# A recurrent and expert kernel: paced transfers, down weights in pieces, gating inside the second attention half, side rows two and two

## The edit

Every part in the order of the diff. The down weights (5 MB) come in four parts, each when a quarter of the first half's weights are picked, the last behind the first slots. GpSimd's scatters and gathers wait for steps and heads, so that they are spread. Plain recurrent steps have two filler matmuls in the second place for one. The pieces that end an attention half are reordered, and the experts' first turn and first product are put into the end of the first half. The shared expert's down product runs before the second half, and VectorE copies it to where the routed rows are added. Gating runs per four tiles of tokens inside the second half: SiLU is y (1 + tanh(y/2)) / 2, ScalarE takes the tanh and VectorE three operations (`output_part`). VectorE takes the four side rows of a pair as two, then attention's operations, then two. Not shown: a semaphore of its own for the gate weights, and the operations on `edge` moved to the first half.

```diff
-            sp.wait_ge(weights_done, 2 * 128)
-            sp.dma_start(down1[:, :, :], w_down.rearrange("p (k n) -> p k n", n=P)).then_inc(experts_loaded, 16)
+            def load_down(c):
+
+                sp.wait_ge(weights_done, (8 * c + 8) * TOPK1)
+                for k in (10 * c, E1 // 4 + 10 * c):
+                    sp.dma_start(down1[:, k:k + 10, :], w_down[:, k * P:(k + 10) * P].rearrange("p (k n) -> p k n", n=P)) \
+                        .then_inc(experts_loaded, 16)
+
+            for c in range(3):
+                load_down(c)
...
+            load_down(3)
...
             for n in range(NT):
+                if n >= 4:
+                    pool.wait_ge(rnn_ready, n * 6 // 5 - 2)
...
+                    if n and k % 2 == 0:
+                        pool.wait_ge(tr_done, (n * TOPK1 + k) // 2 - 3)
...
                     pool.wait_ge(acc1_used, i - 15)
+                    if i % 4 == 2:
+                        pool.wait_ge(tr_done, 2 * (HB * PAIRS + (i - 16) // 4) + 1)
...
+            def gate_y1(m):
+
+                act.wait_ge(acc1_used, m * 32)
+                act.wait_ge(y1_done, m)
+                nc.scalar.activation(th_y.rearrange("p (n d) -> p n d", d=P), xn_tok[:, bass.ds(m * 4 - 4, 4), :],
+                                     ACT.Tanh, scale=0.5).then_inc(y1_silu, 1)
...
+                        elif j == 2 and x and not first:
+                            gate_y1(b - HB)
...
-                for p in (b0 * PAIRS + HB * PAIRS - 2, b0 * PAIRS + HB * PAIRS - 1):
-                    ctx_out(p, True)
+                ctx_out((b0 + HB) * PAIRS - 2, True)
+                if x == 0:
+                    xT_out(0, 0)
+                    nc.scalar.activation(ln_std[:, 0:1], ln_std[:, 0:1], ACT.Silu)
+                ctx_out((b0 + HB) * PAIRS - 1, True)
...
-            for g in range(NG):
-                act.wait_ge(y1_ready, g + 1)
-                nc.scalar.activation(xn_tok[:, 4 * g:4 * g + 4, :], xn_tok[:, 4 * g:4 * g + 4, :], ACT.Silu) \
-                    .then_inc(y1_silu, 1)
+            gate_y1(NG)
...
                 if late:
                     late()
                 else:
-                    keep_warm(1)
+                    keep_warm(2)
...
                 it = i * 2 + u
-                up1(it, 0)
+                if rest:
+                    up1(it, 0)
...
+            def attend_half(b0, x):
+                pe.wait_ge(w_split, x + 1)
+                qk_mm(b0, 0, b0 * PAIRS, x)
+                v_mm_(b0, 0, b0 * PAIRS, x, False)
+                attend(b0, x, True)
+                with pe.Fori(b0 + 1, b0 + HB) as b:
+                    attend(b, x, False)
+                p = (b0 + HB) * PAIRS
+                turn_probs(2 * p - 1, p - 1, 1, True)
+                turn_ctx(p - 2, p + 1 + x)
+                if x == 0:
+                    pe.wait_ge(qk_ready, p + 1)
+                    turn_slots(0, 0, 0)
+                values(2 * p - 2, p - 1, PAIRS - 1, 0, x, True)
+                values(2 * p - 1, p - 1, PAIRS - 1, 1, x, True)
+                project(p - 2, PAIRS - 2, None)
+                if x == 0:
+                    pe.wait_ge(gate_loaded, 16)
+                    pe.wait_ge(table_loaded, 32)
+                    for h in range(2):
+                        pe.reg_load(next_word[h], words[0:1, h:h + 1])
+                    up1(0, 0)
+                turn_ctx(p - 1, p + 1 + x)
+                project(p - 1, PAIRS - 1, None)
+
+            attend_half(0, 0)
+
+
+            pe.wait_ge(v_ready, HB * PAIRS + 1)
+            pe.wait_ge(ctxT_ready, HB * PAIRS)
+            turn_slots(0, 0, 1)
+            expert_turn(0, 0, False)
+            pe.wait_ge(experts_loaded, 16 * 8)
+            pe.wait_ge(o_evicted, HB)
+            expert_turn(0, 1)
...
+            def shared_down_mm(g):
+
+                pe.wait_ge(shared_ready, g + 1)
+                if g >= 2:
+                    pe.wait_ge(y1_filled, g - 1)
+                for s in range(4):
+                    n = 4 * g + s
+                    last = nc.tensor.matmul(ps_t[g % 2][:, P * s:P * s + P], hsT[0:F1, P * n:P * n + P], sd_w[:, :],
+                                            start=True, stop=True)
+                last.then_inc(shared_y, 1)
+
+            for h in range(2):
+                pe.wait_ge(y_out[h], NBODY + 1)
             for g in range(NG):
                 if g >= 2:
                     pe.wait_ge(shared_ready, g - 1)
                 nc.tensor.matmul(ps_y[0:F1, g % 2, :], sg_w[:, :], xnT[:, 512 * g:512 * g + 512],
                                  start=True, stop=True).then_inc(shared_mm, 1)
+                if g:
+                    shared_down_mm(g - 1)
+            shared_down_mm(NG - 1)
             pe.wait_ge(shared_ready, NG)
             for h in range(2):
                 pe.wait_ge(y_stored[h], 16 * (NBODY + 1))
                 pe.wait_ge(xT_ready[h], NBODY + 1)
                 pe.wait_ge(y_out[h], NBODY + 1)
+            pe.wait_ge(y1_filled, NG)
             attend_half(HB, 1)
 
-            pe.wait_ge(o_evicted, B)
-            for g in range(NG):
-                if g >= 2:
-                    pe.wait_ge(y1_ready, g - 1)
-                for s in range(4):
-                    n = 4 * g + s
-                    last = nc.tensor.matmul(ps_y[:, g % 2, P * s:P * s + P], hsT[0:F1, P * n:P * n + P], sd_w[:, :],
-                                            start=True, stop=True)
-                last.then_inc(shared_y, 1)
...
+                if k:
+                    dve.wait_ge(acc1_used, m * 32 + t4 * 8 + k)
+                V.scalar_tensor_tensor(out=xn_tok[:, n, :], in0=row, scalar=w8[:, n, k:k + 1],
+                                       in1=xn_tok[:, n, :], op0=ALU.mult, op1=ALU.add).then_inc(acc1_used, 1)
+
+            def output_part(m, k):
+
+                q = bass.ds(m * 4 - 4, 4)
+                th = th_y.rearrange("p (n d) -> p n d", d=P)
                 if k == 0:
-                    V.tensor_scalar(xn_tok[:, n, :], row, w8[:, n, 0:1], None, ALU.mult).then_inc(acc1_used, 1)
+                    dve.wait_ge(y1_silu, m)
+                    V.scalar_tensor_tensor(out=th, in0=th, scalar=1.0, in1=xn_tok[:, q, :],
+                                           op0=ALU.add, op1=ALU.mult).then_inc(y1_part, 1)
+                elif k == 1:
+                    dve.wait_ge(y1_part, m * 2 - 1)
+                    V.tensor_tensor(th, th, att[:, q, :], ALU.mult).then_inc(y1_part, 1)
                 else:
-                    dve.wait_ge(acc1_used, m * 32 + t4 * 8 + k)
-                    V.scalar_tensor_tensor(out=xn_tok[:, n, :], in0=row, scalar=w8[:, n, k:k + 1],
-                                           in1=xn_tok[:, n, :], op0=ALU.mult, op1=ALU.add).then_inc(acc1_used, 1)
+                    dve.wait_ge(y1_part, m * 2)
+                    V.scalar_tensor_tensor(out=x_tok[:, q, :], in0=th, scalar=0.5, in1=x_tok[:, q, :],
+                                           op0=ALU.mult, op1=ALU.add).then_inc(y1_done, 1)
...
-                    for k in range(4):
-                        if x == 0:
-                            weights_of(b * 4 + j // 2, j % 2 * 4 + k)
-                        else:
-                            add_row(b - HB, j // 2, j % 2 * 4 + k)
+                    def rows_of(ks):
+                        for k in ks:
+                            if x == 0:
+                                weights_of(b * 4 + j // 2, j % 2 * 4 + k)
+                            else:
+                                add_row(b - HB, j // 2, j % 2 * 4 + k)
+
+                    rows_of((0, 1))
                     probs_out(p * 2, not (first and j == 0))
                     qk_low(p + 1, (j + 1) % PAIRS, x)
                     if j == PAIRS - 2:
                         inputs_low(b + 1, x)
                     values_out(p + 1, (j + 1) % PAIRS, x, not (first and j == 0))
+                    rows_of((2, 3))
                     if j == 1 and not first:
                         output_out(b - 1)
+                    if x and not first and 3 <= j <= 5:
+                        output_part(b - HB, j - 3)
...
+            for g in range(NG):
+                dve.wait_ge(shared_y, g + 1)
+                V.tensor_copy(xn_tok[:, 4 * g:4 * g + 4, :], ps_t[g % 2][:, :].rearrange("p (n d) -> p n d", d=P)) \
+                    .then_inc(y1_filled, 1)
+            dve.wait_ge(y1_filled, NG)
+            dve.sem_inc(y1_done, 1)
             attend_half(HB, 1)
-
-            for g in range(NG):
-                q = slice(4 * g, 4 * g + 4)
-                dve.wait_ge(shared_y, g + 1)
-                dve.wait_ge(acc1_used, 32 * g + 32)
-                V.tensor_tensor(xn_tok[:, q, :], xn_tok[:, q, :],
-                                ps_y[:, g % 2, :].rearrange("p (n d) -> p n d", d=P), ALU.add).then_inc(y1_ready, 1)
-            for g in range(NG):
-                q = slice(4 * g, 4 * g + 4)
-                dve.wait_ge(y1_silu, g + 1)
```

(42 more changed lines are left out.)

## What the kernel has to compute

```python
x = L0_attn_x                                   # (16, 256, 128)
xn = _layernorm(x)
s = _L0_attn_ref(xn, ...)   # 256 steps in a row: an SSM state (64) and a GRU state (128), gated and projected
g = _silu(_L0_ffn_ref(xn, ...))                 # 8 experts of 512, top 2, limited capacity
x = x + s * g
xn = _layernorm(x)
s = _L1_attn_ref(xn, ...)   # 16 heads of 64: softmax(q k^T / 8) v, then the output projection
# _L1_ffn_ref: 160 experts of 64, top 8, and a shared one
h1w = silu(einsum('th,eih->eti', x, w_gate)) * combine.T[:, :, None]
routed = einsum('eti,ehi->th', h1w, w_down)
shared = silu(x @ w_gate_shared.T) @ w_down_shared.T
g = _silu(routed + shared)
x = x + s * g
```

## Baseline

| | |
|---|---|
| time, median of 3 executions | 1907.59 us (1901.44 to 1910.12) |
| the profiled execution's time, and its span | 1911.39 us, 1909.6 us |
| busy, share of the span | TensorE 93%, VectorE 65%, ScalarE 46%, GpSimd 37% |
| chain that ended last | TensorE 82%, VectorE 8%, ScalarE 4%, DMA 2% |
| 1000 to 1250 us, first attention half | TensorE clock 1.00 of full speed |
| 1300 to 1500 us, experts | TensorE busy 100%, clock 1.00 |
| 1600 to 1700 us, second attention half | TensorE busy 99.0 of 100 us, clock 1.00 |
| 1880 to 1909.6 us, tail | TensorE busy 15.0 of 29.6 us, clock 0.50 |

### Its profile

How to read it: one execution, slowest core, us unless ns; L and a number is a source line. 1 busy time by engine, 2 the same in 40 slices (tenths; PEclk the granted TensorE clock), 3 DMA queues, 4 the chain that set the end, 5 groups by cost and what they waited for, 6 DMA issues and landing times.

```text
span 1909.6 us, 49399 instructions
## 1 busy us (share of the span) xinstructions
PE 1774.2 (93%) x14357; PEld 1596.6 (84%) x14358; DVE 1247.3 (65%) x4519; ACT 886.3 (46%) x2900; POOL 711.6 (37%) x774
## 2 busy tenths in 40 slices
PE   4879999999999999577999999989999999999996
PEld 2558899999999777454999999979999799999996
DVE  5355444444445554575888888856666588888885
ACT  2212344444444222330566666645555565666663
POOL 1057000000000887301667777700000377776650
PEclk9879999999999999885999999989999999999996
DMA  9701011111100110120111111146666411111111
GB/s 373 298 34 52 20 39 38 33 38 38 38 22 29 32 30 22 50 124 10 50 47 51 49 52 51 51 171 198 197 197 197 118 52 50 50 48 47 47 40 44
DMA packets 153500, 149.33 MB, mean 78 GB/s; under 512 B 16932, under 2 KB 134375, under 8 KB 153063
## 3 DMA queue, kind: packets, MB, share of 16 engines
q1 hardware_dynamic: 130820, 100.98, 16.2%
q0 software_dynamic: 21760, 46.18, 7.8%
q10 hardware_dynamic: 866, 1.51, 0.3%
HBM read 70.95 MB, written 77.66 MB: 78 GB/s over the span
## 4 chain that ended last, share of the span: by engine, by line
PE 82%; DVE 8%; ACT 4%; issue 3%; DMA 2%; DVEq 0%; SPq 0%; POOL 0%; ACTq 0%; POOLq 0%
PE ps_t L1002 9%; PE ps_y L795 7%; PE ps_up L978 6%; PE ps_y L991 5%; PE ps_y L853 5%; PE ps_up L844 4%; PE ps_up L1102 4%; PE ps_t L1119 4%; PE ps_rec L946 4%; PE ps_rec L808 3%; PE ps_rec L810 3%; PE ps_t L813 3%; PE ps_t L811 3%; PE ps_rec L969 3%; PE ps_t L1020 2%
## 5 line engine op out<-in xcount | busy, mean ns | idle before, releaser
L527 POOL DMA_INDIRECT rows_g<-ys_dram,slot x256 | 245.8, 960 | 367.4 <-DMA ys_dram<-slots_y 266.6
L679 ACT ACTIVATE probs<-ps_up,negmax 128x256 f32<-128x256 f32 x512 | 241.4, 486 | 270.2 <-DVE negmax L1525 270.2
L517 POOL DMA_INDIRECT xs_dram<-xn_tok,slot x256 | 249.6, 975 | 195.8 <-DVE slot L1427 95.4
L1002 PE MATMUL ps_t<-v_sb,probsT 128*128 128x64 f32 x2048 | 258.5, 269 | 2.0 <-DVE ctx_sb L1508 0.6
L1002 PEld LDWEIGHTS ps_t<-v_sb,probsT 128*128 128x128 f32 x2048 | 249.2, 192 | 5.5 <-issue 5.3
L1305 DVE SCALAR_TENSOR_TENSOR mixn<-ps_rec,cols_sb,th_r 128x16 f32<-128x16 f32 x256 | 59.8, 234 | 229.0 <-PE ps_rec L810 128.5
L795 PE MATMUL ps_y<-zeros 128*128 128x512 bf16 x656 | 198.9, 382 | 0.0
L1525 DVE TENSOR_REDUCE negmax<-ps_up 128x2 f32<-128x512 f32 x256 | 164.6, 685 | 30.3 <-PE ps_up L978 30.3
L991 PE MATMUL ps_y<-misc,probs 128*128 128x128 f32 x1024 | 162.2, 281 | 0.8 <-ACT probs L679 0.5
L572 ACT ACTIVATE th_r<-ps_rec 128x16 f32<-128x16 f32 x256 | 46.5, 182 | 210.5 <-PE ps_rec L808 210.4
L799 PEld LDWEIGHTS ps_rec<-gin,misc 128*128 128x128 f32 x514 | 97.7, 190 | 46.4 <-DVE slot_to L1293 13.8
(11 more groups left out here) (244 smaller groups left out, 4517.3 us busy)
## 6 DMA issues: line engine op xcount, KB each, us to landing
xs_dram<-zeros SPq DMA_DIRECT2D x52, 512.0 KB, 10.4
xn_tok<-xs_dram SPq DMA_DIRECT2D x88, 256.0 KB, 2.8
ys_dram<-slots_y SPq DMA_DIRECT2D x84, 256.0 KB, 2.4
slots_x<-xs_dram SPq DMA_DIRECT2D x41, 128.0 KB, 2.1
ys_dram<-slots_y SPq DMA_DIRECT2D x40, 128.0 KB, 1.8
gate<-w_gate SPq DMA_DIRECT2D x1, 5120.0 KB, 19.4
down<-w_down SPq DMA_DIRECT2D x1, 5120.0 KB, 14.9
w_sb<-w POOLq DMA_DIRECT2D x16, 256.0 KB, 4.7
```

Of the source, the lines that this page charges most:

```text
L517: nc.gpsimd.indirect_dma_start(xs_dram, bass.IndirectOffsetOnAxis(ap=slot[:, n, k:k + 1], axis=0), xn_tok[:, n, :], None).then_inc(scatter ...
L527: nc.gpsimd.indirect_dma_start(rows_g[:, i % 16, :], None, ys_dram, bass.IndirectOffsetOnAxis(ap=slot[:, i // TOPK1, i % TOPK1:i % TOPK1 + ...
L679: nc.scalar.activation(probs[:, a, i, :], ps_s[a][:, T * i:T * i + T], ACT.Exp, bias=negmax[:, a, i:i + 1], accum_out=sums[:, j % 4, i, a: ...
L1002: last = nc.tensor.matmul(ps_ctx[:, P * i + HD * a:P * i + HD * a + HD], probsT[:, a, kc, P * i:P * i + P], v_sb[:, j % 2, kc, HD * a:HD * ...
```

## On the chip

Slower: a run takes 3.8% more time than it did.

The changed kernel takes 1978.03 us (median of 10, 1973.72 to 1982.37) and the kernel before, run beside it, 1908.67 us (1900.55 to 1911.58). The ratio is 1.0375, 95% interval 1.0357 to 1.0393. That is 69.4 us slower where 19 us faster was forecast. One execution, with the scatter's extra wait taken out of the changed kernel, took 6653.5 us, belongs to the slow runs and is left out; all others compared here are fast ones.

What follows compares the result with a forecast made beforehand. TensorE was taken to bound the kernel through nearly all stages the change touches. The terms -23 - 10 - 3 + 7 + 8 + 2 sum to -19, from 1907.6 to 1889 us, range 1877 to 1903.

Steps and rivals of the forecast that it cites:

- the order of VectorE's side rows: In attention pairs: taking side rows two and two can recover little, as TensorE hardly idles; counted as 0.
- pacing: GpSimd's scatters and gathers made to wait for steps and heads: counted as 0 in the sum.
- Gating inside the half: Second attention half: 7 x 3 VectorE operations of 0.69 us, 14.5 us in all, mostly into idle time; +2 us.
- Shared down product before the second half: Between experts and attention: the moved product needs about half of its 14.03 us at full clock; +7 us.
- The tail: Behind the second attention half: of 28.1 us, some 5.1 us remain once down product and gating move; -23 us.
- the reordered last pair: End of each attention half: one turn and projection leave it, an estimate of 1.5 us each; -3 us.
- The filler in the plain steps: 96 plain recurrent steps: one more 0.22 us matmul each, of which about 0.08 us doesn't fit; +8 us.
- a hidden wait of 0.14 us: Plain recurrent step: first product's 0.34 us against 0.20 in the next, the difference read as waiting that filler can use.
- The border before the experts: Slots wait 15.32 us for a transfer queued behind the whole down weights; two thirds counted as gained, -10 us.
- The forecast's way to a slower kernel: No TensorE slack in steps, filler costs 21 us, all 14.5 us of gating on the half's path: 1914 us; slower: 0.07.

## Afterwards

### Why the prediction was wrong

**Main cause: the order of VectorE's side rows, which was given zero.** The forecast said that taking them two and two could change little, as TensorE hardly idles. That step failed: TensorE's 99% showed that it set the pace before, not how close behind it VectorE's round was. A pair's round has two parts. The first goes from VectorE's score maxima through the exponentials (ScalarE) and the transposes (TensorE) to VectorE's copy of the transposed scores: 2.90 us before and 2.81 after, whether four side rows or two stand in it. The second is all that VectorE does from that copy to the next maxima: 2.27 us without side rows. Rows ahead of the copy cost nothing as long as VectorE waits there anyway; rows behind it add to the round. With two behind, the round in the first half is 2.81 + 2.88 = 5.69 us where TensorE needs 5.51, and VectorE stands idle 0.92 us ahead of the copy. Put alone on the kernel before, this order made it 49.2 us slower (1954.26 us against 1905.02). With the two rows as the very last of a pair, behind its last attention operation, it still took 1946.69 us against 1903.76. With three rows ahead of the copy and one behind it took 1909.87 us against 1903.34, only 6.5 us more: most pairs of the first half stayed at 5.51 us, as that round just fits under TensorE's.

**Second cause: the scatter's extra wait, also given zero.** The forecast took pacing for harmless. In the changed kernel the scatter before the experts waits for a count of transposes as well, at every second transfer. The transfer then starts 0.77 us behind the landing it also waits for, against 0.30 us before, so two take 2.99 us for 2.52. Over 256 transfers that and some waits for the count itself (the profile puts 23 waits, 27 us, down to it) stretched the scatter from 350 to 410 us, past the end of the half. Its slack before was about 19 us (1240.42 to the last copy at 1259.12). Without this wait alone the changed kernel took 1954.51 us, 23.5 us less, and the transfers started after 0.30 us again, two in 2.52; without it and with the rows in one block 1902.67 us. That the 0.77 us come from a separate wait instruction is argued from the trace and not shown: the chain there has a landing, 0.02 us on GpSimd's queue at the line of the wait for that landing, and 0.72 us until the transfer starts. No run varied the number of waits and nothing else. The Trainium skill, "Perfetto Trace Analysis", section "Identifying Dependency Chains", says that an instruction that waits on several engines may have extra semaphore instructions ahead of it; the queue's record at the wait's line fits that. The same page of the Trainium skill, section "DMA Instruction — SWDGE (GPSIMD)", has an instruction pushed into a wait queue, where it waits for its semaphores while the sequencer is free for the next one. If so, a lone wait would overlap the decoding and a separate one would not, which would fit 0.30 and 0.77 us; no run here tests it.

**The two causes overlap.** From the changed kernel, undoing the order took away 31.4 us, the scatter's wait 23.5, and both 75.4. With the order undone the first attention half ended 20 us earlier, but the experts started no earlier, since the slots weren't there. With both undone 1902.67 us are left, against 1905.02 for the kernel before: -2.4 us, with an interval that reaches no change (ratio 0.9969 to 1.0002), where the forecast had -19 for all the rest. So the two zeros explain the slowdown, but the forecast would have missed without them too; the next two terms and, by about 2 us, the filler are where.

**Gating inside the half, forecast +2.** In the changed kernel with the rows in one block again the second half takes 45.9 us per sequence with gating against 45.0 in the kernel before, and 359.8 against 353.4 us from first to last copy: +6.4 us. (With the scatter's wait gone too it is 361.1 us, but 1.4 us of that is its first pair, 6.81 us for 5.38, where the granted clock is 0.58 from 1520 to 1530 us and was 1.00 before.) I took the gating operations (0.69 us) as filling idle time by busy share. They stand behind the copy, so their pairs go from about 5.5 to between 5.8 and 5.9 us; on top of the split rows they reach 6.44 us.

**Shared down product before the second half, forecast +7.** Measured +10.5: from the end of the experts' last product to the first copy 16.4 us before (1502.75 to 1519.18) and 26.9 after (1545.53 to 1572.41). Its matmuls took 9.0 us, more than half of their old 14.03. TensorE also stands idle for 1.3 us ahead of them: the last slot rows must first leave the PSUM banks (where TensorE's results stand) that it uses, with two copies of 0.70 us and a store of 2.30 us between them. This way begins at 1542.77, and the experts' last products cover only part of it, as the busy times of that stretch show (stretch and its length; busy us and instructions of TensorE, its weight loads, VectorE, ScalarE, GpSimd; clock, DMA share, GB/s):

```profile
1542.77:1546.81 4.04, 2.47 (x20) 2.12 (x19) 2.12 (x4) 0.58 (x1) 0.00 (x0) 1.00 0.41 130
```

The forecast left that wait out.

**Right in size.** The tail: forecast -23 and -1.5 for the reordered last pair, measured -23.8 us. The filler in the plain steps: forecast +8, measured about +10 (in the changed kernel the first 40 steps take 98.9 us for 92.6, the last 56 take 138.6 for 134.6), 0.11 us a step of the 0.22 that a filler lasts. The forecast read a hidden wait of 0.14 us off one step and took it for all. The steps differ: in the first 40 three of four had little or none and a step grew by 0.16 us on average, in the last 56 by 0.07. The border before the experts: forecast -10 and -1.5; with the scatter free and rows in one block it measured -11.4 (from the half's last copy to the end of the experts' last product 232.2 us for 243.6).

The forecast's way to a slower kernel, fillers and gating fully exposed, gave 1914 us. It named neither of the two causes.

### What to carry to other kernels

An engine that is 87% busy beside one that is 99% busy isn't free: before moving work on it, find the round that passes through both, and see which of its instructions stand in a stretch that waits anyway and which behind it. Here a place ahead of a wait was free for four operations of 0.3 us; one of them behind it cost 6.5 us in the whole kernel and two cost 49. Before a transfer queue is paced, compare its rate with the stage that hides it: the slack was 19 us in 352, and a second wait at every second transfer used it up.

### What the runs showed of the hardware

- A GpSimd indirect transfer of 128 rows with one wait started 0.30 us after the record of the one ahead and after the landing it waited for, 1.26 us from start to start; where a second wait stood ahead of every second transfer, that one started 0.77 us behind the landing, and two took 2.99 us. Which part of the waiting costs the 0.47 us is not shown.
- TensorE's records overlap, so a short wait of a matmul shows no gap. In plain steps of the kernel before, the step's first product has a record of 0.36 to 0.39 us whether it waited or not; what moves is its start, 0.27 us behind that of the product ahead of it in the step at 702.47 us and 0.15 in the one at 704.72. In the chain of waits the same two show as 0.34 and 0.20 us. In the first 40 steps those with 0.20 us took about 2.25 us and those with 0.36 took 2.40; with a filler of 0.22 us more nearly every one shows 0.20 and takes 2.46 us.
